# Token halves as two rounds of Strassen products, with the second half's gates taken out of the head loop

## The edit

The gate projections of tokens 1024 to 2047 leave the head loop (14 groups per head in place of 16). Heads 0 and 8 of them are done directly (`G` groups), the other 14 heads as 7 Strassen quads. The second half's attention output is stored without its gate, and GpSimd multiplies it by gate and root after each quad. Feed-forward and output then run in two rounds of 8 + 8 quads each: round 0 over the second half of the tokens, round 1 over the first. All of them are Strassen quads but the first of round 1, which is done as 64 direct matmuls. The differences of xn for Strassen are made early, spilled to DRAM and loaded back; the raw xn and the first half's heads are spilled and loaded back for round 1, so that both rounds use one set of buffers. The pieces of the feed-forward weights are spaced evenly, one in three groups. Cut to its core:

```diff
...
@@ -47,17 +44,16 @@
     groups = []
     for tg in range(NTG):
         groups += [("v", 0, 4 * tg + i) for i in range(4)]
-        groups += [(kind, 0, tg) for kind in ("k", "q", "gate")]
+        groups += [(kind, 0, tg) for kind in ("k", "q")]
+        if tg < 2:
+            groups.append(("gate", 0, tg))
     for h in range(1, NH):
         groups += [("k", h, tg) for tg in range(NTG)]
         if h % 4 == 0:
             groups += [("v", h, tt) for tt in range(NTT)]
-        groups += [(kind, h, tg) for kind in ("q", "gate") for tg in range(NTG)]
-    groups += [("F", fc, tg) for fc in range(2) for tg in range(2)]
-    for fc in range(NFC):
-        groups += [("O", fc, tg) for tg in range(2)]
-        if fc + 2 < NFC:
-            groups += [("F", fc + 2, tg) for tg in range(2)]
+        groups += [("q", h, tg) for tg in range(NTG)]
+        groups += [("gate", h, tg) for tg in range(2)]
+    groups += [("G", h, tg) for h in (0, 8) for tg in (2, 3)]
     return groups
 
 
...
+    pieces = [BASE[1] + 1 + 3 * u for u in range(64)]
...
+def make_quads():
+    quads = [(0, "G", p) for p in range(1, NPAIR)]
+    for r in range(2):
+        quads += [(r, "F", 0), (r, "F", 1)]
+        for p in range(NPAIR):
+            quads.append((r, "O", p))
+            if p + 2 < NPAIR:
+                quads.append((r, "F", p + 2))
+    return quads
+
+
+QUADS = make_quads()
+NQ = len(QUADS)
+QINDEX = {q: n for n, q in enumerate(QUADS)}
+ND = QINDEX[1, "F", 0]
+NF7 = QINDEX[0, "F", NPAIR - 1]
+NO7 = QINDEX[0, "O", NPAIR - 1]
...
+def products(n):
+    if n == ND:
+        return ("c12", "c22", "c11", "c21")
+    if n == 0:
+        return ("m1", "m2", "m6", "m5", "m4", "m3", "m7")
+    if QUADS[n][1:] == ("O", 0):
+        return ("m1", "m2", "m5", "m7", "m6", "m4", "m3")
+    if n == NQ - 1:
+        return ("m1", "m6", "m7", "m4", "m5", "m3", "m2")
+    return ("m1", "m2", "m6", "m5", "m7", "m4", "m3")
+
+
+def sums(n):
+    if n == 0:
+        return ("c11", "u2", "u4", "c12", "u3", "c22", "c21")
+    if n == NQ - 1:
+        return ("u2", "u3", "c21", "u4", "c22", "c12", "c11")
+    return ("c11", "u2", "u4", "u3", "c22", "c21", "c12")
+
+
...
+        def whole(n, what):
+            row, tok = ROWTOK[what]
+            wait_ring(e, n, what)
+            for c in range(16):
+                i = e.matmul(pbank(n, what)[:],
+                             wblk(n, 2 * row + c // 8)[:, (c % 8) * 128:(c % 8 + 1) * 128],
+                             xnT[:, c * T + (2 + tok) * 512:c * T + (3 + tok) * 512],
+                             start=(c == 0), stop=(c == 15))
+            i.then_inc(pe_m, 1)
+
+        for n, (r, kind, p) in enumerate(QUADS):
+            wait_set(e, n, 0)
+            if n == ND:
+                wait_set(e, n, 1)
+                for i in range(4):
+                    e.wait_ge(d_xr[i], 16)
+                for what in products(n):
+                    whole(n, what)
+                continue
+            if (kind, p) == ("O", 0):
+                if r == 0:
+                    e.wait_ge(g_app, 4 * NPAIR)
...
+            for i, m in enumerate(products(n)):
+                if m in ("m5", "m6") and i < 3:
...
+                    e.wait_ge(v_s34, n + (0 if n > ND else 1))
+                if n == 0 and m == "m7":
+                    e.wait_ge(d_t3, 16)
+                if (kind, p) == ("O", 0) and m in ("m4", "m5", "m6", "m7"):
+                    e.wait_ge(v_od, 4 * r + {"m5": 1, "m7": 2, "m6": 3, "m4": 4}[m])
+                if n == ND + 1 and m in ("m4", "m5", "m6", "m7"):
+                    e.wait_ge(v_xb, {"m5": 1, "m7": 2, "m6": 3, "m4": 4}[m])
...
+                cols = O_sb[:, h * T + c * 512:h * T + (c + 1) * 512]
+                if c < 2:
+                    e.wait_ge(v_gate, 2 * h + c + 1)
+                    e.scalar_tensor_tensor(out=cols, in0=pO[:], scalar=normw[:, h:h + 1],
+                                           in1=gate[:, c * 512:(c + 1) * 512],
+                                           op0=ALU.mult, op1=ALU.mult).then_inc(v_og, 1)
+                else:
+                    e.tensor_scalar_mul(out=cols, in0=pO[:],
+                                        scalar1=normw[:, h:h + 1]).then_inc(v_og, 1)
...
+        def difference(buf, i, done, base):
+            t1, t2, t3, t4 = combos(buf)
+            b11, b21, b22 = raws(buf)
+            if i == 0:
+                e.tensor_sub(out=t1, in0=t3, in1=b11).then_inc(done, 1)
...
+        def o_difference(r, i):
+            if i == 0:
+                if r == 0:
+                    e.wait_ge(g_app, 4 * NPAIR)
+                    e.wait_ge(d_obs, 16 * NH)
+                else:
+                    for k in range(NPAIR):
+                        e.wait_ge(d_or[k], 16)
+            difference(O_sb, i, v_od, 4 * r)
...
+        def x_difference(i):
+            if i == 0:
+                e.wait_ge(pe_m, START[NF7 + 1])
+                for k in range(4):
+                    e.wait_ge(d_xr[k], 16)
+            if i == 1:
+                e.wait_ge(pe_m, made(ND, "c22"))
+            difference(xnT, i, v_xb, 0)
...
+        def root_heads(h):
+            if h == 0:
+                e.wait_ge(d_rb, 48)
+            for tok, root in enumerate((tmp0, rt)):
+                cols = O_sb[:, h * T + tok * 512:h * T + (tok + 1) * 512]
+                e.tensor_tensor(out=cols, in0=cols, in1=root[:], op=ALU.mult).then_inc(v_root, 1)
...
         def sum_out(n, what, m, src):
...
+            t = halves(tmp[j % 2][:])
+            x = xo_tile(r, p, what)
+            sum_up(n, tmp[j % 2][:], m, src)
             e.wait_ge(v_add, added(n, what))
-            e.wait_ge(a_g, 4 * p + TILE_OF[what] + 1)
-            scaled(j, out_tile(j), k)
+            e.wait_ge(a_g, gated(QINDEX[r, "F", p], what))
+            e.tensor_tensor(out=t, in0=t, in1=g, op=ALU.mult).then_inc(v_mulr, 1)
             if what == outs(n)[0]:
-                e.wait_ge(d_xq[p % 2], 64 * (p // 2 + 1))
-            residual(j, xT_tile(p, *PLACE[what]))
+                e.wait_ge(d_xq[p % 2], 64 * (NPAIR // 2 * r + p // 2 + 1))
+            e.wait_ge(v_mulr, j + 1)
+            e.tensor_tensor(out=x, in0=t, in1=x, op=ALU.add).then_inc(v_fin, 1)
...
                 if what in after:
                     e.wait_ge(v_add, added(n, after[what]))
                 if what in stored:
                     sum_up(n, stored[what], *operands[what])
                 else:
                     sum_out(n, what, *operands[what])
-                if what == "u2" and 0 < n < NQ - 1:
+                if what == "u2" and n + 1 < NQ and n + 1 != ND:
                     weight_sums(n + 1)
+                if 2 <= n < 8 and what in ("u4", "u3", "c21"):
+                    h = 3 * (n - 2) + ("u4", "u3", "c21").index(what)
+                    if h < NH:
+                        root_heads(h)
+                if (kind, p) == ("F", 1) and what in ("u3", "c22", "c21", "c12"):
+                    o_difference(r, ("u3", "c22", "c21", "c12").index(what))
...
+            if G == NHEADG + 2:
+                weight_sums(0)
         for n in range(NQ):
-            combine(n)
+            if n != ND:
+                combine(n)
+                continue
+            x_difference(0)
+            weight_sums(n + 1)
+            for i in range(1, 4):
+                x_difference(i)
 
...
+        def copy_m1(n):
+            e.wait_ge(pe_m, made(n, "m1"))
+            back = n - 2
+            if back >= 0 and back != ND:
+                e.wait_ge(v_add, added(back, "c11"))
+                e.wait_ge(v_add, added(back, "u2"))
+            e.copy(out=s_m1[n % 2], in_=pbank(n, "m1")[:]).then_inc(a_m1, 1)
...
+            e.wait_ge(v_add, added(n, what))
+            if kind == "G":
+                e.activation(out=g, in_=g, func=AF.Tanh, scale=0.5).then_inc(a_tanh, 1)
+                e.wait_ge(a_tanh, applied(p, what))
+                e.activation(out=g, in_=g, func=AF.Copy, scale=0.5, bias=0.5).then_inc(a_g, 1)
+            else:
+                e.activation(out=g, in_=g, func=AF.Silu,
+                             bias=biasW[:, 2 * p + row:2 * p + row + 1]).then_inc(a_g, 1)
...
+        def load_set(n):
+            r, kind, p = QUADS[n]
+            k = nth_load(n)
+            for row in range(2):
+                e.dma_start(out=wraw(n, row),
+                            in_=wffn_dram[2 * p + row]).then_inc((d_fs, d_ft)[row][k % 3], 16)
+
+        def reload_x(i):
+            c0, tg = ((0, 2), (8, 2), (0, 3), (8, 3))[i]
+            e.dma_start(out=block(xnT, c0, tg), in_=xb_dram[i]).then_inc(d_xr[i], 16)
...
+            if n == NO7:
+                e.wait_ge(pe_m, START[n + 1])
+                e.wait_ge(d_obs, 16 * NH)
+                for k in range(NPAIR):
+                    e.dma_start(out=heads_view(k), in_=ob_dram[k]).then_inc(d_or[k], 16)
...
+        def spill_heads(h):
+            e.wait_ge(v_root, 2 * h + 2)
+            e.dma_start(out=ob_dram[h % 8, :, h // 8, :],
```

(130 more changed lines are left out.)

469 lines of the change are left out of this document (218 added, 251 removed).

## The program it belongs to

```python
xn = layernorm(x)                                    # per token
q, k, v = split(silu(xn @ w_qkv.T))                  # 16 heads of 128
o = causal linear attention with decay, per head     # (q k^T * decay) v, block by block
o = norm_w * o * rsqrt(mean(o * o) + 1e-6)           # mean over all 2048 features
s = (sigmoid(xn @ w_gate.T) * o) @ w_out.T
w = einsum(sigmoid(pweight) - sigmoid(nweight), exps * sigmoid(mask_weight)) * scale
g = silu(xn @ w.T + bias)
out = x + s * g
```

## Where the time went without the edit

| what | value |
|---|---|
| median of 3 timed runs | 1441.13 us (1437.89 to 1443.55) |
| the profiled execution: its own time | 1437.21 us |
| its span on the slowest core | 1435.7 us (all cores 1433.0 to 1435.7) |
| granted clock of the cores | 0.991 to 0.995 |
| TensorE busy | 1405.9 us (98%) |
| VectorE busy | 880.3 us (61%) |
| ScalarE busy | 521.7 us (36%) |
| GpSimd busy | 163.7 us (11%) |
| DMA, mean | 136 GB/s; 52.9% of the 16 engines' span on the software queue, 15.0% and 4.4% on two hardware queues |
| chain of waits, shares | PE 87%, DVE 6%, DMA 3%, issue 2% |

### Profiler output for the unedited kernel

One profiled execution on the slowest core, in us unless ns is written; L12 is line 12 of the kernel. 1 busy time (PEld: TensorE's weight loads), 2 busy tenths in 40 slices (PEclk: granted clock), 3 DMA queues, 4 the chain that ended last, 5 costly groups with the idle time before them and its releaser, 6 DMA issues.

```text
span 1435.7 us, 22367 instructions; the slowest of 8 cores (1433.0 to 1435.7 us)
## 1 busy us (share of the span) xinstructions
PE 1405.9 (98%) x7724; PEld 689.4 (48%) x7724; DVE 880.3 (61%) x1500; ACT 521.7 (36%) x608; POOL 163.7 (11%) x396
## 2 busy tenths in 40 slices
PE   6899999999999999999999999999999999999997
PEld 4555555544454554455454445554444444444443
DVE  6664578574456774457667445676653433897877
ACT  1465345345345544444455434453201001111111
POOL 1452011011111101101111111100000000000000
PEclk7999999999999999999999999999999999999999
DMA  9850967777797858778978788675376665977983
GB/s 216 249 147 8 144 116 124 128 129 113 126 144 113 134 93 142 120 120 142 144 116 133 125 134 134 101 127 110 74 184 156 147 158 133 183 182 156 190 162 97
DMA packets 70085, 195.79 MB, mean 136 GB/s; under 512 B 7380, under 2 KB 19796, under 8 KB 67800
## 3 DMA queue, kind: packets, MB, share of 16 engines
q0 software_dynamic: 33792, 117.45, 52.9%
q1 hardware_dynamic: 28280, 60.91, 15.0%
q10 hardware_dynamic: 7904, 16.01, 4.4%
HBM read 286.61 MB, written 25.17 MB: 217 GB/s over the span
## 4 chain that ended last, share of the span: by engine, by line
PE 87%; DVE 6%; DMA 3%; issue 2%; POOL 1%; ACT 1%; DVEq 0%; POOLq 0%; SPq 0%; ACTq 0%
PE pP L603 49%; PE pP L600 13%; PE pP L619 4%; PE pKV L603 2%; PE pSC L603 2%; PE pO L603 2%; DMA xtile<-x 2%; PE pTR L619 2%; PE pSC L619 2%; PE pO L619 2%; PE pKV L619 2%; PE pSS L619 1%; DMA pieces_sb<-wv 1%; DVE kv_f L710 1%; PE pTR L489 1%
## 5 line engine op out<-in xcount | busy, mean ns | idle before, releaser
L603 PE MATMUL pP<-xnT,wsl 128*128 128x512 bf16 x3584 | 802.6, 379 | 0.0
L603 PEld LDWEIGHTS pP<-xnT,wsl 128*128 128x128 bf16 x3584 | 344.7, 98 | 387.8
L1085 ACT ACTIVATE pieces_sb<-pieces_sb 128x2048 bf16<-128x2048 bf16 x128 | 243.6, 1903 | 7.0 <-DMA pieces_sb<-pn 6.9
L600 PE MATMUL pP<-wsl,xnT 128*128 128x512 bf16 x768 | 168.2, 379 | 0.0
L710 DVE SCALAR_TENSOR_TENSOR kv_f<-kv_f,bd,pKV 128x128 f32<-128x128 f32 x224 | 77.7, 347 | 82.4 <-PE pKV L500 64.0
L600 PEld LDWEIGHTS pP<-wsl,xnT 128*128 128x128 bf16 x768 | 74.6, 98 | 87.8
L750 DVE TENSOR_TENSOR pieces_sb<-pieces_sb 128x2048 bf16<-128x2048 bf16 x64 | 78.1, 1220 | 31.1 <-ACT pieces_sb L1085 31.1
L1034 ACT ACTIVATE pP<-pP 128x512 f32<-128x512 f32 x64 | 37.3, 583 | 146.5 <-PE pP L603 146.5
L696 DVE TENSOR_SCALAR k_td<-pTR,kdec 128x1024 bf16<-128x1024 bf16 x32 | 24.0, 751 | 106.8 <-PE pTR L489 106.8
L1024 ACT ACTIVATE q_dim<-pP 128x512 bf16<-128x512 f32 x64 | 38.2, 596 | 140.9 <-PE pP L603 140.9
L1046 ACT ACTIVATE g_t<-pP,biasW 128x512 f32<-128x512 f32 x32 | 22.0, 687 | 182.9 <-PE pP L603 182.9
(11 more groups left out here) (237 smaller groups left out, 1548.7 us busy)
## 6 DMA issues: line engine op xcount, KB each, us to landing
pieces_sb<-pn POOLq DMA_DIRECT2D x128, 512.0 KB, 7.9
wsl<-wproj POOLq DMA_DIRECT2D x48, 512.0 KB, 11.0
xtile<-x SPq DMA_DIRECT2D x16, 1024.0 KB, 10.5
outT<-outb SPq DMA_DIRECT2D x49, 256.0 KB, 4.8
wsl<-wout POOLq DMA_DIRECT2D x20, 512.0 KB, 6.4
wffn_scr<-wst SPq DMA_DIRECT2D x64, 128.0 KB, 6.2
wsl<-wffn_scr SPq DMA_DIRECT2D x16, 512.0 KB, 6.0
xT_fc<-xT SPq DMA_DIRECT2D x16, 512.0 KB, 5.7
```

Of the source, the lines that this page charges most:

```text
L600: i = e.matmul(pP[G % 3][:], xnT[:, c * T + b * 128:c * T + (b + 1) * 128], rhs, start=(c == 0), stop=(c == NFC - 1))
L603: i = e.matmul(bank(G)[:], wsl[w % NW][:, c * 128:(c + 1) * 128], rhs[:, c * T + b * 512:c * T + (b + 1) * 512], start=(c == 0), stop=(c = ...
L1085: e.activation(out=half, in_=half, func=AF.Tanh, scale=0.5).then_inc(a_pn, 1)
```

## On the chip

Run time went up by 4.7%.

The changed kernel takes 1508.09 us (median; 1507.46 to 1508.32 us), against 1439.51 us before in the same comparison. The ratio is 1.047, 95% interval 1.044 to 1.050. The profiled execution took 1507.85 us, with 1489.1 to 1506.3 us on the eight cores and a mean granted clock of 0.963 to 0.972, where before had 0.991 or more. One execution of the four here (1576.55 us) and a few of the experiments had the clock of one die lowered, as the kernel before has at times too: the ranges, the ratios and the times of the experiments leave these out, and the median here would be 1507.85 us without it.

The account below looks back on a forecast made before the run. The prediction took TensorE as the bound, busy 199.67 of 200 us in the head loop and 40.00 of 40 in the Strassen stage. 1441 - 38 + 15 = 1418 us, 8 times in 10 within 1402 to 1438.

Parts of the forecast that it names:

- The matmul term: Gates, feed-forward and output: 176 fewer matmuls at 0.2157 us each take 38.0 us off TensorE's path.
- the sum of what the change gives back: Estimated 15 us: 3 for loading differences, 9 over seven gate quads, 3 for the differences made in one quad per round.
- the blocking between GpSimd and VectorE: Gate quads: tight VectorE work beside GpSimd's multiplies put at 9 us; an exclusive SBUF lock only as the slower case.
- the denser weight pieces of the head loop: Head loop: they cost little, as VectorE is busy 115.06 of 200 us there; no us given.
- the way to a slower kernel: Gate quads: ten VectorE operations per quad each wait 1.4 us for GpSimd; ends near 1450 us; chance of slower 0.11.
- the ring of 8 banks: Gate quads: said to hide some of VectorE's lag, leaving 9 us over seven quads.
- The load of the differences ahead of the first quad: After the head loop: asks some 180 GB/s where the last stage moves 174; 3 us.
- the three megabytes needed by the third product: First quad: differences that must be back before its third product, about 17 us after the head loop.
- The four differences in one quad: Each round: four of 2.29 us with 11 sums make 16.8 us against 12.1; mostly hidden, 3 us in all.

Follow-up runs that it names:

- the six edits together: Changed kernel with GpSimd's multiplies on one column, xn stores spread, half pieces, piece load ahead of four slabs, an eighth of both reloads: 1424.43 us, ratio to before 0.992.

## Review

### Why the prediction was wrong

The prediction forecast 1418 us, faster by 23 us; the change is slower by 69 us. The matmul term held: 176 fewer, 38 us, and the 13 undisturbed quads in the middle of the Strassen rounds take 157.5 us against 157.0 us worked out. The step that failed is the sum of what the change gives back: 107 us where 15 were forecast, mostly in three places. It lacked a term for transfers that come late in the head loop and at round 1, and had the blocking between GpSimd and VectorE at a quarter of its cost.

- **The main cause: transfers that the order of work now needs on time.** On the slowest core TensorE lost 43 us before the first gate quad, 8 us in it and 20 us at round 1, 71 in all; relieving the transfers (stores spread, pieces halved and ordered, both reloads of round 1 cut to an eighth) gave 47 us on top of the 36 us of GpSimd's multiplies: 1424.4 us against 1471.6 us. The prediction gave them 3 us, all for the first quad. It said that the denser weight pieces of the head loop cost little, as VectorE is busy 115 of 200 us there. That looked at the mean load of one engine and not at what its work waits for. With 32 groups out of the loop, 64 pieces fill it without a gap, one in three groups: ScalarE's wait for them went from 6.9 to 43.1 us. Together with the stores named next, the first gate quad began 43 us late. Spreading the eight 1 MB stores of xn, which all stood at one group in front of the small stores of made weights in SyncE's queue, brought 18 us back (1490.0 us). Loading half of each piece brought 13 us (1495.0 us). Issuing the piece load that comes due with four weight slabs ahead of them, on the whole computation, gave 8 to 11 us in two runs. In the changed kernel a piece load behind four slabs took 23 us, the median 7.2 us; the slowest of the kernel before took 21.7 us, but the next piece was due seven groups later there and not three. This points to the deadline that changed and not to the transfer; no run put the old spacing of the pieces back, so it is not shown.
- **The reload for round 1 was no term of the sum at all.** 4 MB of xn and 4 MB of heads are issued from 1247 to 1308 us, with the weights of the direct quad between them in the same queue, at a DMA share of 0.98 from 1260 to 1300 us, and TensorE waits 18.1 us ahead of the direct quad. With an eighth of the xn only 7 us came back and a 10.7 us wait for the heads took its place.
- **GpSimd's multiplies: the mechanism was named as the way to a slower kernel, but priced at 9 us in the sum.** The nine quads after the first lost 36 us. With GpSimd's operations on one column these quads had 32 of them back, the kernel took 1471.6 us, 36 us less, and VectorE's weight sums went from 1.5 us to 0.69 us. With VectorE's own root multiplies cut in place of them 18 us came back and the weight sums stayed at 1.5 us. So it is the blocking: a VectorE operation with both inputs in SBUF that meets a multiply of GpSimd ends 0.55 us after it, while sums out of PSUM are not touched. The prediction took 9 us because it let the ring of 8 banks hide most of the lag; but the lag of one quad adds to that of the last, 4 us a quad on average, and TensorE first waits in the fourth quad and then in nearly every one. And it counted the gate quads alone: 21 of the 36 us fell there, 15 in the three quads after them, which had no term.
- **The load of the differences ahead of the first quad, 3 us forecast, cost 8**: 5.9 us of waiting, and then the next 8 matmuls took 3.57 us in place of 1.89 us. The prediction priced the three megabytes needed by the third product, and TensorE did not wait for these. It waited for the fourth, which may be issued only when the last direct gate group is done (959.4 us): it took 16.3 us and was needed 11 us later.
- **The four differences in one quad, 3 us forecast for two rounds, cost 4 or a little more**: in the first round the waits on them are 0.4 to 0.9 us each, 3.2 us in all once GpSimd's multiplies are out of the way, and the quad takes 15.9 us against 12.1; in the second round the quad lost 0.5 us with the six edits together and 2 us in the changed kernel.

The slower clock made a hole dearer: in the 3.4 us right after the 5.9 us wait, with TensorE idle before them, the granted clock was 0.50, the lower of its two levels. The main causes do not simply add. The four cuts that measured 36, 18, 7 and 13 us alone (GpSimd, stores, reload of xn, pieces) gave 58 together and not 74, since a wait taken away uncovered the next: with the wait ahead of the direct quad gone, TensorE waited 18.6 us for the heads. With an eighth of the reload of the heads and the issue order as well, the kernel took 1424.4 us, 84 us less than the changed kernel and 0.8% less than before (with that work left out). That accounts for 84 of the 107 us. Of the rest, on the slowest core, 10 us lie in the first gate quad (8.5 the wait for its reload), 4 in the first output quad, and 10.5 us ahead of the first gate quad are not split further by a run. Which of order and volume of the piece loads weighs more is also open: the run that changed the order alone moved the time nearly as foretold but ScalarE's wait for pieces only from 43 to 39 us.

### What to carry to other kernels

When work is taken off the engine that sets the pace, list every transfer that was paced by it, with its bytes, its queue and what stands ahead of it there, and check each against the shorter stage; a mean busy share says nothing of a load that comes due behind 2 MB. Large stores that nobody waits for do harm if a small store with a waiting writer is in the same queue: spreading these gave 18 us for a few lines. And do not give GpSimd elementwise work beside a VectorE that works from SBUF on the critical path; move it where VectorE reads PSUM, or count the whole length of each GpSimd operation against VectorE.

### What the runs showed of the hardware

- A VectorE operation on two bf16 operands in SBUF takes 0.69 us alone (128x1024) and mostly 1.46 to 1.57 us when a GpSimd multiply is under way; it ends 0.55 us after GpSimd's. With one operand in PSUM it keeps 0.68 us. GpSimd's 128x512 multiply takes 1.16 us (bf16 result) or 1.27 us (float32) when free, and 1.42 or 1.71 us when it meets such an operation, so it holds up VectorE for longer than VectorE's own work would last.
- Of eight 1 MB stores to DRAM in rows of 1 KB, issued one after the other, one held SyncE's queue 22.8 us (the others 0.6 to 8.4 us), and the first 128 KB store issued behind them landed after 35.3 us.
- Four slab loads of 512 KB issued together raised the landing time of a 512 KB load issued behind them in the same queue from a median of 7.2 us to 23 us.
